# Four-way row-tiled score matmuls, block values by DMA, and tile-by-tile steps in a Trainium2 kernel of linear attention and mixture of experts

## The chip, the cores and the metric

The kernel runs on all 8 cores of one Trainium2 chip. The metric is the device time of the slowest core in microseconds (us). Each core works on its own: two cores share one of four batch sequences, both compute the dense layers for the whole sequence of 512 tokens, and each keeps half of the tokens for the last stage. No core waits for another.

## What is computed

Everything is float32. For each sequence of 512 tokens with 128 features:

```python
# block 0: norm, keys, values, a running softmax pool over tokens, norm, a signed linear map, norm
# block 1: four layers (L = 4, 16 heads of 8 features, chunked causal linear attention)
q, k, v = x @ Wq + bq, x @ Wk + bk, x @ Wv + bv
q, k = elu(q) + 1, elu(k) + 1
out = (q @ KV_before + tril(q @ k.T) @ v) / (q . Ksum + eps)      # per head
x = ln(x + out @ Wo + bo)
x = ln(x + gelu(x @ W1 + b1) @ W2 + b2)
# then a norm, and 8 experts: each takes the tokens with the highest gates, gelu MLP, weighted sum, norm
```

## The kernel before

**Units and loops.** Each sequence is cut into two groups of 256 tokens (`G = 2`, `T = 256`), and a group into two tiles of 128 tokens (`NT = 2`). The four layers times two groups are eight units. Each engine's program is written out by hand as a loop over `u` from 0 to 8 (L580 for TensorE, L800 for ScalarE, L1118 for VectorE, and one for GpSimd): loop `u` holds the attention of unit `u` and the feed-forward part (the MLP) of unit `u - 1`, which belongs to the other group. So the two groups take turns, and the order inside a loop is nothing but the order of the code. Engines meet by semaphores only (`wait_ge`). Loop 0 has no MLP and prepares keys and queries of unit 1 as well; loop 8 has the last MLP. After it come the experts.

**Attention of a unit.** TensorE projects keys (L396), values (L407) and queries (L401). VectorE makes `v_tm`, `kT` and `qT` from them, and the running sum `k_sum` (L1023). Chunks are of 32 tokens (`C = 32`), 8 per unit. The steps that the change touches:

- `keys_g`: the keys four times over, each time with only the heads of one of four classes kept. VectorE writes three (L1017), GpSimd the fourth (L1303).
- `queries_j`: the queries copied by ScalarE into a block form, four copies of 32 partitions each (L771), so that one full matmul makes the scores of four groups of heads at once.
- `scores(u, i)` (L435): four full 128x128x128 matmuls, into one bank each for `i = 0` and `i = 1`; `mask_scores` (L1043) applies the causal mask on VectorE.
- `v_blk`: values by ScalarE into a block form, four copies of 32 partitions (L765); `states(u)` (L423) multiplies them with the keys by token, and `prefix_states` (L1029, L1033, L1036) sums over chunks on VectorE.
- `values_g`: values spread by sixteen small copies, eight by GpSimd and eight by VectorE (L288).
- `denominators` (L442) on TensorE, then logarithm and exponential on ScalarE (L782, L786).
- `attend_before` (L455, 28 or 32 matmuls of 32x32) and `attend_within` (L465, 32 matmuls of 128x32), both into `o_ps`; `divide` (L1054) writes `attT`; `output` (L474) follows, and the residual sum `y1` (L1060).

**MLP of a unit.** Norm of `y1` (L889 to L897), transposes on TensorE (L483), `x1T` by ScalarE (L754), up-projection (L494), four gelus (L776) between two table loads (L825, L829), down-projection (L504), residual sum (L1072), norm, transposes (L513), `xT` by ScalarE (L796), which is the input of unit `u + 1`.

**keep_clock** (L332) are matmuls of the identity that nobody reads. **GpSimd** also makes the two-step residuals (L1326 to L1340), the product of queries and key sums (L1321), and in loops 0 and 1 three adds on whole rows (L1299, L1369, L1291). **SyncE** issues all loads at the start and the two stores at the end; in between its queue is empty.

## Time and profile before

| | us |
|---|---|
| median of 3 runs | 197.24 |
| lowest, highest | 196.69, 198.3 |
| the profiled execution | 198.12 |
| its span on the slowest core | 196.3 |
| its spans on all eight cores | 192.4, 193.0, 194.8, 192.2, 196.3, 193.5, 194.5, 192.5 |

The profile records one execution; the page is that of the slowest core, core 4. A span runs from a core's first to its last instruction, so the execution's own time has 1.8 us outside of it. PE is TensorE's matmuls, PEld its weight loads, DVE VectorE, ACT ScalarE, POOL GpSimd, SP SyncE. A float32 matmul leaves two records of each kind. "L435" is line 435 of the kernel before. A matmul's record includes its way through the array, so records overlap; how long a group takes is read from its first start to its last end.

### The profile page before, as it was taken

What the parts mean: (1) busy time and instruction counts of PE and PEld (TensorE: products, weight loads), DVE (VectorE), ACT (ScalarE), POOL (GpSimd) and SP (SyncE); (2) the same over time, 40 slices, a digit from 0 to 9 for tenths busy, and PEclk for the clock granted to TensorE, in tenths of its full rate; (3) what the DMA queues carried; (4) which work ended last, traced back from release to release, by engine and by line L of the source; (5) the groups of instructions that cost most, each with busy time, mean ns of one, the idle gap of its engine ahead of it and who ended that gap; (6) DMA issues with size and microseconds to landing.
All of it is one profiled execution on the core that took longest, in us unless ns stands there. A gap on an engine that the chain in (4) does not pass through costs nothing.

```text
span 196.3 us, 5371 instructions; the slowest of 8 cores (192.2 to 196.3 us)
## 1 busy us (share of the span) xinstructions
PE 166.8 (85%) x2110; PEld 146.4 (75%) x2110; DVE 149.1 (76%) x458; ACT 120.3 (61%) x266; POOL 76.1 (39%) x171
## 2 busy tenths in 40 slices
PE   6394779686879899899899899899899999999992
PEld 6263457576679688688688678688688899999982
DVE  2668737997595977987977987987988273799965
ACT  3253345435953995994995985985972744743453
POOL 7980001843832732722722812833810634100010
PEclk9858557999996999999999999999999999999999
DMA  3988839980000000000000000000000000000000
GB/s 99 254 239 200 277 109 319 275 252 9 2 3 3 0 0 5 0 3 3 0 3 3 0 2 3 5 0 3 5 0 3 0 3 0 2 3 0 0 3 27
DMA packets 7849, 10.40 MB, mean 53 GB/s; under 512 B 1168, under 2 KB 4624, under 8 KB 7696
## 3 DMA queue, kind: packets, MB, share of 16 engines
q1 hardware_dynamic: 7824, 10.06, 17.8%
q8 instruction: 17, 0.28, 0.6%
q14 instruction: 8, 0.07, 0.1%
HBM read 9.93 MB, written 0.13 MB: 51 GB/s over the span
## 4 chain that ended last, share of the span: by engine, by line
PE 40%; ACT 30%; DVE 20%; issue 4%; DMA 2%; POOL 1%; SPq 1%; DVEq 0%; ACTq 0%
PE bank L504 7%; PE bank L553 6%; ACT v_blk L765 6%; ACT queries_j L771 5%; PE bank L546 5%; ACT L825 5%; PE bank L332 4%; ACT hidden L776 3%; DVE values_g L288 3%; PE bank L396 3%; DVE bn L889 3%; PE bank L455 3%; PE bank L435 2%; DMA x_in<-in_x 2%; ACT x1T L754 2%
## 5 line engine op out<-in xcount | busy, mean ns | idle before, releaser
L332 PE MATMUL bank<-ident 128*128 128x128 f32 x172 | 27.2, 304 | 1.5 <-POOL ident L1253 1.5
L332 PEld LDWEIGHTS bank<-ident 128*128 128x128 f32 x172 | 25.1, 216 | 2.7 <-POOL ident L1253 1.5
L288 POOL COPY values_g<-v_tm 32x64 f32<-32x64 f32 x64 | 17.2, 269 | 5.4 <-POOL qk_sum L1321 2.0
L504 PEld LDWEIGHTS bank<-w,hidden 128*128 128x128 f32 x128 | 15.0, 191 | 5.8 <-ACT hidden L776 5.7
L435 PE MATMUL bank<-queries_j,keys_g 128*128 128x128 f32 x128 | 17.0, 276 | 2.3 <-ACT queries_j L771 1.8
L504 PE MATMUL bank<-w,hidden 128*128 128x128 f32 x128 | 16.5, 281 | 2.8 <-ACT hidden L776 2.8
L288 DVE COPY values_g<-v_tm 32x64 f32<-32x64 f32 x64 | 17.3, 270 | 2.0
L435 PEld LDWEIGHTS bank<-queries_j,keys_g 128*128 128x128 f32 x128 | 15.9, 191 | 3.2 <-issue 2.7
L862 ACT ACTIVATE hidden<-bank 128x512 f32<-128x512 f32 x16 | 9.5, 597 | 14.0 <-PE bank L546 14.0
L1326 POOL TENSOR_TENSOR res<-z,rows_l 128x256 f32<-128x256 f32 x8 | 6.4, 802 | 29.4 <-DVE z L897 29.4
L553 PE MATMUL bank<-we,hidden 128*128 128x128 f32 x128 | 17.1, 277 | 0.0
L668 ACT ACTIVATE lv<-mv,ln_eps 128x2 f32<-128x2 f32 (+1 forms) x24 | 7.1, 295 | 16.3 <-DVE mv L892 15.4
L546 PE MATMUL bank<-ownT,we 128*128 128x128 f32 x128 | 16.7, 276 | 0.0
L494 PE MATMUL bank<-x1T,w 128*128 128x256 f32 x64 | 15.9, 392 | 0.0
L553 PEld LDWEIGHTS bank<-we,hidden 128*128 128x128 f32 x128 | 15.6, 192 | 0.0
L546 PEld LDWEIGHTS bank<-ownT,we 128*128 128x128 f32 x128 | 15.4, 192 | 0.0
L1017 DVE TENSOR_SCALAR keys_g<-kT,same_g 128x256 f32<-128x256 f32 x24 | 14.2, 642 | 0.0
L1336 POOL TENSOR_TENSOR res<-z,rows_l 128x256 f32<-128x256 f32 x6 | 4.4, 728 | 25.0 <-DVE z L897 25.0
L494 PEld LDWEIGHTS bank<-x1T,w 128*128 128x128 f32 x64 | 11.5, 189 | 3.0 <-ACT x1T L754 1.5
L765 ACT ACTIVATE v_blk<-v_tm 32x256 f32<-32x256 f32 x32 | 13.1, 411 | 0.6
L771 ACT ACTIVATE queries_j<-qT 32x256 f32<-32x256 f32 x32 | 13.1, 410 | 0.6
L776 ACT ACTIVATE hidden<-bank,cols_l 128x256 f32<-128x256 f32 x32 | 12.7, 474 | 0.1
(192 smaller groups left out, 379.9 us busy)
## 6 DMA issues: line engine op xcount, KB each, us to landing
we<-in_we SPq DMA_DIRECT2D x1, 2048.0 KB, 11.7
rows_l<-in_rows_l SPq DMA_DIRECT2D x1, 1792.0 KB, 15.6
w<-in_w SPq DMA_DIRECT2D x1, 1024.0 KB, 15.9
w_qkv<-in_w_qkv SPq DMA_DIRECT2D x1, 768.0 KB, 10.4
x_in<-in_x SPq DMA_DIRECT2D x2, 128.0 KB, 3.3
w<-in_w SPq DMA_DIRECT2D x1, 256.0 KB, 3.6
w_o<-in_w_o SPq DMA_DIRECT2D x1, 256.0 KB, 16.2
rows<-in_rows SPq DMA_DIRECT2D x1, 192.0 KB, 15.9
```

What stands on the lines that cost most here:

```text
L288: return eng.tensor_copy(dst[:, :, r, :, g, :], src[:, :, :, g, :])
L332: pe.matmul(banks[bank][:, 0:128], ident[:, :], ident[:, :], start=True, stop=True)
L435: mm = pe.matmul(s_ps[i][:, k * 128:(k + 1) * 128], keys_g[:, u % 2, n, :, :], queries_j[:, u % 2, n, :, :], start=True, stop=True)
L494: mm = pe.matmul(h_ps[f], w_1[:, layer(u), f * 128:(f + 1) * 128], x1T[:, u % 2], start=True, stop=True)
L504: mm = pe.matmul(y2_ps[:, t * 128:(t + 1) * 128], hidden[:, u % 2, f, t * 128:(t + 1) * 128], w_2[:, layer(u), f, :], start=(f == 0 and t ...
L546: mm = pe.matmul(u_ps[i % 3][:, f * 128:(f + 1) * 128], we_1[:, e, f * 128:(f + 1) * 128], ownT[:, g, :], start=True, stop=True)
L553: mm = pe.matmul(y_ps(i), h_e[:, i % 4, f * 128:(f + 1) * 128], we_2[:, i % E, f, :], start=(f == 0), stop=(f == NF - 1))
L765: act.activation(v_blk[q, u % 2, :, r, :], v_tm[q, u % 2], ACT.Copy).then_inc(s_vb, 1)
L771: act.activation(queries_j[q, u % 2, :, j, :], qT[q, u % 2].rearrange("p (n c) -> p n c", c=C), ACT.Copy).then_inc(s_qj, 1)
L776: act.activation(hidden[:, u % 2, f], h_ps[f], ACT.Gelu, bias=cols_l[:, layer(u), 6 + f:7 + f])\
L825: act.preload_act_table_set(GELU)
L1017: dve.tensor_scalar(keys_g[:, u % 2, :, g, :], kT[:, u % 2].rearrange("p (n c) -> p n c", c=C), same_g[:, g:g + 1], None, ALU.mult).then_i ...
```

## The change

- **Scores by rows of 32.** `queries_j` is gone. `scores` has 16 matmuls for four chunks instead of 4: for each chunk one per set of 32 partitions, which multiplies 32 rows of `keys_g` (128 columns) with 32 columns of `qT`. The four sets write into four banks. One mask operation then reads all four banks.
- **Block values by DMA.** From unit 1 on, `v_blk` is written by four DMAs on SyncE's queue. Unit 0 still uses ScalarE.
- **By tile of 128 tokens.** The divide, the output, `y1` with its statistics, the transposes and ScalarE's part of both norms, and the up-projection go by tile, each with its own semaphore count.
- **Banks.** The eight banks are one tensor, and their contents are dealt out anew. Since scores share banks with queries, output, transposes and denominators, `scores` and `denominators` have new waits.
- **Order.** The fourth `keys_g` goes from GpSimd to VectorE. VectorE does the first norm ahead of the keys, the value copies in two fours around the first mask, and the prefix of the states behind them. On ScalarE the copy of keys to tokens stands between the third and the fourth gelu. On TensorE the states stand behind the first half of the down-projection, the denominators behind the states. Five keep-clock matmuls become two from loop 1 on (the loop 0 ones stay five), one at a loop's end goes, and so does the wait of `attend_before` for `y1`.

The core of the diff:

```diff
+        def block_values(sp, u):
+            sp.wait_ge(s_v, u + 1)
+            for r in range(RT):
+                q = slice(C * r, C * r + C)
+                sp.dma_start(v_blk[q, u % 2, :, r, :], v_tm[q, u % 2]).then_inc(q_blk[u % 2], 16)
...
             def scores(u, i):
-                pe.wait_ge(s_kg, 3 * (u + 1))
-                pe.wait_ge(s_kp, u + 1)
-                pe.wait_ge(s_qj, 4 * (u + 1))
-                if u == 0:
-                    pe.wait_ge(s_xT, G)
-                for k in range(4):
-                    n = 4 * i + k
-                    mm = pe.matmul(s_ps[i][:, k * 128:(k + 1) * 128], keys_g[:, u % 2, n, :, :],
-                                   queries_j[:, u % 2, n, :, :], start=True, stop=True)
+                if i:
+                    pe.wait_ge(s_p, 2 * u + 1)
+                    pe.wait_ge(s_ld, u + 1)
+                else:
+                    pe.wait_ge(s_kg, 4 * (u + 1))
+                    pe.wait_ge(s_q, u + 1)
+                    if u:
+                        pe.wait_ge(s_y1, NT * u)
+                        pe.wait_ge(s_x1T, NT * u)
+                    else:
+                        pe.wait_ge(s_xT, G)
+                for n in range(4 * i, 4 * i + 4):
+                    for j in range(4):
+                        q = slice(32 * j, 32 * j + 32)
+                        mm = pe.matmul(s_ps[:, j, n * C:(n + 1) * C], keys_g[q, u % 2, n, :, :],
+                                       qT[q, u % 2, n * C:(n + 1) * C], start=True, stop=True)
...
             def denominators(u):
                 pe.wait_ge(s_qk, u + 1)
-                pe.wait_ge(s_kv, u + 1)
+                pe.wait_ge(s_p, 2 * u + 1)
...
             def divide(u):
-                dve.tensor_tensor(attT[:, :], o_ps, inv_T[:, :], ALU.mult).then_inc(s_att, 1)
+                for t in range(NT):
+                    at = slice(t * 128, (t + 1) * 128)
+                    dve.tensor_tensor(attT[:, at], o_ps[:, at], inv_T[:, at], ALU.mult).then_inc(s_att, 1)
...
             def residual_sum1(u):
                 p = u % 2
-                dve.wait_ge(pe_wo, u + 1)
                 dve.wait_ge(s_res, u + 1)
-                dve.tensor_tensor(y1[:, p], tiles(wo_ps), res[:, group(u)], ALU.add).then_inc(s_y1, 1)
-                dve.wait_ge(s_y1, u + 1)
-                stats(y1[:, p], bn1[:, p], mv1[:, p], s_bn1, s_mv1, u + 1)
+                for t in range(NT):
+                    dve.wait_ge(pe_wo, NT * u + t + 1)
+                    dve.tensor_tensor(y1[:, p, t], wo_ps[t], res[:, group(u), t], ALU.add).then_inc(s_y1, 1)
+                    dve.wait_ge(s_y1, NT * u + t + 1)
+                    dve.bn_stats(bn1[:, p, t, :], y1[:, p, t, :]).then_inc(s_bn1, 1)
...
             def norm1_to_features(u):
-                act.wait_ge(pe_z1T, u + 1)
-                act.activation(x1T[:, u % 2], z1T_ps, ACT.Identity, bias=cols_l[:, layer(u), 3:4],
-                               scale=cols_l[:, layer(u), 2:3]).then_inc(s_x1T, 1)
+                for t in range(NT):
+                    act.wait_ge(pe_z1T, NT * u + t + 1)
+                    act.activation(x1T[:, u % 2, t * 128:(t + 1) * 128], z1T_ps[t], ACT.Identity,
+                                   bias=cols_l[:, layer(u), 3:4], scale=cols_l[:, layer(u), 2:3]).then_inc(s_x1T, 1)
```

Two pieces of ScalarE's program, loop 2 and on. The kernel before, from the copy of the last norm to the end of the gelus:

```order
L796 ACTIVATE xT<-bank,cols_l 128x256
L746 ACTIVATE k_exp<-bank,cols_l 128x256
L668 ACTIVATE lv<-mv,ln_eps 128x2
L670 ACTIVATE rs<-lv 128x2
L750 ACTIVATE q_exp<-bank,cols_l 128x256
L765 ACTIVATE v_blk<-v_tm 32x2x128 x4
L759 ACTIVATE keys_tm<-bank 128x256
L754 ACTIVATE x1T<-bank,cols_l 128x256
L771 ACTIVATE queries_j<-qT 32x8x32 x4
L825 ACT_TABLE_LOAD
L776 ACTIVATE hidden<-bank,cols_l 128x256 x4
```

The changed kernel, the same place:

```order
L813 ACTIVATE xT<-bank,cols_l 128x128 x2
L768 ACTIVATE k_exp<-bank,cols_l 128x256
L690 ACTIVATE lv<-mv,ln_eps 128x2
L692 ACTIVATE rs<-lv 128x2
L772 ACTIVATE q_exp<-bank,cols_l 128x256
L777 ACTIVATE x1T<-bank,cols_l 128x128 x2
L833 ACT_TABLE_LOAD
L792 ACTIVATE hidden<-bank,cols_l 128x256 x3
L782 ACTIVATE keys_tm<-bank 128x256
L792 ACTIVATE hidden<-bank,cols_l 128x256
```

The eight copies of 32 partitions are gone, `x1T` and `xT` are in two halves, and `keys_tm` has moved behind the third gelu.

VectorE, a middle loop with an even unit, between the first residual sum's statistics and the second residual sum. Before:

```order
L1010 TENSOR_TENSOR v_tm<-bank,rows_l 128x256
L996 TENSOR_SCALAR k_min<-k_exp 128x256
L998 SCALAR_TENSOR_TENSOR kT<-bank,bias_one,k_min 128x256
L897 TENSOR_SCALAR z<-y,mv,rs 128x128 x2
L1003 TENSOR_SCALAR q_min<-q_exp 128x256
L1005 SCALAR_TENSOR_TENSOR qT<-bank,bias_one,q_min 128x256
L1023 SCALAR_TENSOR_TENSOR k_sum<-ones,kT 128x256
L1017 TENSOR_SCALAR keys_g<-kT,same_g 128x8x32 x3
L1029 TENSOR_TENSOR kv<-bank,same_g_wide 128x256
L1036 SCALAR_TENSOR_TENSOR state<-scan_keep,kv 128x256
L288 COPY values_g<-v_tm 32x2x4x8 x8
L1043 TENSOR_TENSOR probs<-bank,causal 128x512
```

The changed kernel, the same stretch (`z` is the first norm, `probs` the masked scores):

```order
L907 TENSOR_SCALAR z<-y,mv,rs 128x128 x2
L1006 TENSOR_SCALAR k_min<-k_exp 128x256
L1008 SCALAR_TENSOR_TENSOR kT<-bank,bias_one,k_min 128x256
L1027 TENSOR_SCALAR keys_g<-kT,same_g 128x8x32 x4
L1013 TENSOR_SCALAR q_min<-q_exp 128x256
L1015 SCALAR_TENSOR_TENSOR qT<-bank,bias_one,q_min 128x256
L1033 SCALAR_TENSOR_TENSOR k_sum<-ones,kT 128x256
L288 COPY values_g<-v_tm 32x2x4x8 x4
L1054 TENSOR_TENSOR probs<-bank,causal 128x4x128
L288 COPY values_g<-v_tm 32x2x4x8 x4
L1039 TENSOR_TENSOR kv<-bank,same_g_wide 128x256
L1046 SCALAR_TENSOR_TENSOR state<-scan_keep,kv 128x256
```

The norm stands ahead of the keys, four key copies ahead of the queries, and four value copies directly behind the running sum of the keys; the states' prefix has moved from ahead of the first mask to behind it.

TensorE in loop 0, from the first score group to the states' use, with what each instruction waits for. Before:

```order
L435 MATMUL bank<-queries_j,keys_g 128x128 [waits s_qj,s_xT,s_kp,s_kg]
L435 MATMUL bank<-queries_j,keys_g 128x128 x3
L442 MATMUL bank<-qk_sum,same_head 128x256 [waits s_kv,s_qk]
L435 MATMUL bank<-queries_j,keys_g 128x128 [waits s_qj,s_xT,s_kp,s_kg]
L435 MATMUL bank<-queries_j,keys_g 128x128 x3
L396 MATMUL bank<-xT,w_qkv 128x256 [waits s_ktm,s_xT]
L455 MATMUL bank<-qT,state 32x32 [waits s_st]
```

The changed kernel (`s_p` counts masks, `s_ld` logarithms of denominators):

```order
L455 MATMUL bank<-qT,keys_g 128x32 [waits s_xT,s_q,s_kg]
L455 MATMUL bank<-qT,keys_g 128x32 x15
L462 MATMUL bank<-qk_sum,same_head 128x256 [waits s_p,s_qk]
L455 MATMUL bank<-qT,keys_g 128x32 [waits s_ld,s_p]
L455 MATMUL bank<-qT,keys_g 128x32 x15
```

The denominators now wait for the first mask, and the second score group for that mask and the logarithm; the keys of unit 1 and the states' use still stand behind it.

## Rows read from the trace of the kernel before

**Rows 1.** The page, slowest core: span, busy time of each engine, one load:
```profile
span 196.3 us, 5371 instructions; the slowest of 8 cores (192.2 to 196.3 us)
...
PE 166.8 (85%) x2110; PEld 146.4 (75%) x2110; DVE 149.1 (76%) x458; ACT 120.3 (61%) x266; POOL 76.1 (39%) x171
...
x_in<-in_x SPq DMA_DIRECT2D x2, 128.0 KB, 3.3
```

**Rows 2.** Spans and mean granted TensorE clock by core:
```profile
core 0: 192.4 us, clock 0.963
...
core 4: 196.3 us, clock 0.938
```

**Rows 3.** The chain of waits, 105.0 to 119.5 us (start, us, what):
```profile
110.31 0.42 ACT queries_j L771
...
115.86 0.89 PE bank L435 x8
116.75 1.12 PE bank L455 x64
117.87 0.69 PE bank L465 x50
```

**Rows 4.** Timeline of VectorE, 89.0 to 105.6 us (start, us, what, [idle before <-releaser]):
```profile
89.59 0.42 DVE L1054 TENSOR_TENSOR attT<-bank,inv_T 128x256 f32<-128x256 f32 x1 [0.34 <-PE bank L465]
90.82 0.42 DVE L1060 TENSOR_TENSOR y<-bank,res 128x256 f32<-128x256 f32 x1 [0.80 <-PE bank L474]
...
94.95 1.97 DVE L1017 TENSOR_SCALAR keys_g<-kT,same_g 128x256 f32<-128x256 f32 x3
...
98.08 1.95 DVE L288 COPY values_g<-v_tm 32x64 f32<-32x64 f32 x8
...
101.45 0.42 DVE L1072 TENSOR_TENSOR y<-bank,res 128x256 f32<-128x256 f32 x1 [0.70 <-PE bank L504]
...
104.04 0.42 DVE L1054 TENSOR_TENSOR attT<-bank,inv_T 128x256 f32<-128x256 f32 x1 [0.22 <-PE bank L465]
```

**Rows 5.** Timeline, VectorE and GpSimd in loops 0 and 1:
```profile
37.33 3.71 DVE L288 COPY values_g<-v_tm 32x64 f32<-32x64 f32 x8
...
38.28 0.79 POOL L1299 TENSOR_TENSOR res<-x,rows 128x256 f32<-128x256 f32 x1
...
41.07 1.29 DVE L1043 TENSOR_TENSOR probs<-bank,causal 128x512 f32<-128x512 f32 x2
...
43.00 0.41 DVE L1054 TENSOR_TENSOR attT<-bank,inv_T 128x256 f32<-128x256 f32 x1
...
43.33 1.00 DVE L1017 TENSOR_SCALAR keys_g<-kT,same_g 128x256 f32<-128x256 f32 x3
...
59.35 0.42 DVE L1054 TENSOR_TENSOR attT<-bank,inv_T 128x256 f32<-128x256 f32 x1
```

**Rows 6.** Timeline of TensorE in loops 0 and 1:
```profile
27.80 1.06 PE L396 MATMUL bank<-xT,w_qkv 128*128 128x256 f32 x2
...
38.27 0.60 PE L442 MATMUL bank<-qk_sum,same_head 128*128 128x256 f32 x2
...
58.81 0.46 PE L465 MATMUL bank<-probs,values_g 128*32 128x32 f32 x32 [1.03 <-DVE probs L1043]
59.20 0.60 PE L332 MATMUL bank<-ident 128*128 128x128 f32 x2
```

**Rows 7.** Single lines, TensorE: count, ns min/median/max, first and last start:
```profile
L572 PE MATMUL bank<-ffn,qk_sum x8: 251/251/272, 186.5 to 187.3; 32*128 32x8 f32 x8
L455 PE MATMUL bank<-qT,state x56: 220/221/243, 102.2 to 103.1; 32*32 32x32 f32 x56
```

**Rows 8.** Lines by form, ScalarE: xcount, busy us, mean ns:
```profile
L782 ACT ACTIVATE log_den<-bank,att_eps 128x256 f32<-128x256 f32 x8 | 3.8, 475 | 1.8 <-PE bank L442 1.7
...
L796 ACT ACTIVATE xT<-bank,cols_l 128x256 f32<-128x256 f32 x6 | 3.4, 564 | 9.2 <-PE bank L513 9.2
...
L881 ACT ACTIVATE probs<-bank,w_tok 128x128 f32<-128x128 f32 x8 | 2.2, 383 | 2.3 <-DVE w_tok L1213 2.3
```

More of the change, by code:

```diff
@@ L309, in _ @@
             sp.dma_start(we_2[:, :, :, :], a["we_2"].rearrange("e (f p) d -> p e f d", p=128)).then_inc(ld_e, 16)
+            for u in range(1, UNITS):
+                block_values(sp, u)
             o_v = out.rearrange("(g p) d -> g p d", p=128)
@@ L488, in mlp_up @@
                     pe.wait_ge(ld_1, 16)
-                pe.wait_ge(s_x1T, u + 1)
-                for f in fs:
-                    if u and f == 0:
-                        pe.wait_ge(s_y2, u)
-                        pe.wait_ge(s_xT, min(G + u, UNITS))
-                    mm = pe.matmul(h_ps[f], w_1[:, layer(u), f * 128:(f + 1) * 128], x1T[:, u % 2],
-                                   start=True, stop=True)
+                if u and fs[0] == 0:
+                    pe.wait_ge(s_y2, u)
+                for t in range(NT):
+                    pe.wait_ge(s_x1T, NT * u + t + 1)
+                    at = slice(t * 128, (t + 1) * 128)
+                    for f in fs:
+                        mm = pe.matmul(h_ps[f][:, at], w_1[:, layer(u), f * 128:(f + 1) * 128], x1T[:, u % 2, at],
+                                       start=True, stop=True)
                 mm.then_inc(pe_h, 1)
@@ L598, in _ @@
                     norm1_to_features(u - 1)
+                if u == 1:
+                    scores(u, 0)
                 if u == UNITS:
                     keep_clock(3)
[L601 removed]
+                if u == 0:
                     states(u)
[L603 to L604 removed]
+                    keep_clock(4, 2)
                     norm_to_features(5, 0).then_inc(p_x2, 1)
[L606 removed]
                 if u:
                     mlp_up(u - 1, (0, 1))
+                if 2 <= u < UNITS:
+                    keys_to_tokens(u)
+                if u:
                     mlp_up(u - 1, (2, 3))
[L610 to L613 removed]
+                if u < UNITS and u != 1:
+                    scores(u, 0)
                 if u:
                     mlp_down(u - 1, (0, 1))
[L616 to L617 removed]
+                    if u < UNITS:
+                        states(u)
+                if u < UNITS:
+                    denominators(u)
+                if u == UNITS:
+                    own_to_features(0)
+                if u:
                     mlp_down(u - 1, (2, 3))
@@ L827, in _ @@
                         gelu(u - 1, f)
+                        if f == 2 and u < UNITS:
+                            keys_to_tokens(u)
                 if 1 <= u < UNITS:
@@ L1015, in spread_keys @@
                 dve.wait_ge(s_k, u + 1)
-                for g in range(3):
+                for g in range(4):
                     dve.tensor_scalar(keys_g[:, u % 2, :, g, :], kT[:, u % 2].rearrange("p (n c) -> p n c", c=C),
```

177 lines of the change are left out of this document (76 added, 101 removed).

## The prediction

> **What bounds the kernel now.** I read the page first, then the cores, then the chain of waits of one loop in the middle, then each engine's timeline in that loop, and last loops 0 and 1, where the pipeline fills. On the slowest core TensorE is busy for 85% of the span, VectorE for 76%, ScalarE for 61% [rows 1]. These shares mix stages. The cores differ because of TensorE's clock: 192.4 us at a mean of 0.963, 196.3 us at 0.938 [rows 2]. In a loop of the middle the chain goes over ScalarE first (four block-value copies and four query copies, of 0.42 us each, are on it; one stands for all), and then over TensorE: second score group 0.89, states 1.12, values 0.69 [rows 3]. VectorE is not named there, yet it has little room: in the loop from one divide (89.59) to the next (104.04), 14.45 us, it is idle for 0.80 before the residual sum, 0.70 before the second one and 0.22 before the divide [rows 4], together 1.72. So it works for 12.73 of 14.45 us, and a change that frees ScalarE and TensorE can win 1.7 us of a loop at most, less what it gives to VectorE.
>
> **Copies on ScalarE.** Eight copies of 0.42 with 0.02 between them, 3.5 us per loop, go away: block values become four DMAs from SyncE's queue (idle in this stretch, nobody queues behind them but the output), queries are read in place. The DMAs' landing isn't in the trace for this shape; between 0 and some 7 us after the values are ready it costs nothing, since the matmuls that read them now stand behind the first half of the down-projection. The table load and the gelus then start some 3 us earlier in the loop. What is late next is VectorE.
>
> **Score matmuls.** A group was 4 full matmuls, 0.89 us on the chain (eight records). It becomes 16 of 32 rows, 128 columns and 32 moving columns, in two passes: 32 records. The nearest row with 32 rows and 128 columns starts eight records between 186.5 and 187.3, 0.115 us each, all on one set of rows [rows 7]. The nearest with four sets of rows in turn is the state matmul: 56 records in 0.9 us, so four of them take about 0.065 [rows 7]. From both: if four sets load beside each other, a round of four takes 0.115 for the load and about 0.035 for the rest, and a group 8 x 0.15 = 1.2 us; if loads hide behind matmuls, 0.9; if they go one after another, 32 x 0.115 = 3.7. I take 1.2, as the state rows do run four at a time. That is 0.3 more per group, beside VectorE's work, so it costs nothing in the middle loops up to about 0.5 per group.
>
> The Trainium skill, TensorE: Matmul & The Clock Gate, section LDWEIGHTS (loading the stationary operand), says that a load takes as long for 32 rows as for 128, because columns set it; by that rule, the trace agrees with 0.115 us at 32 rows. Read alone it gives the 3.7 us of the last case; its section Packing small matmuls — row/col tiling lets loads overlap only between different row groups, which here they are.
>
> **VectorE's work in a middle loop.** Each term against the 12.73. The fourth masked key copy comes over from GpSimd. Three took 1.97 beside GpSimd's adds [rows 4], 1.00 where it was idle [rows 5]; four now take between 1.33 and 2.6, and as they stand earlier, beside only the end of GpSimd's residual, I take 1.67: 0.3 less than before. The divide and the first residual sum are cut in two. Two halves of a 0.42 us operation come to about 0.5 with their overlap, and each sum now waits for its own half: +0.28 together. Eight value copies took 1.95 [rows 4], but 3.71 in loop 0, where three GpSimd adds (0.79 the first) ran beside them and held them up [rows 5]. The first four now start just as GpSimd's product of queries and key sums does (it waits for the same k_sum): one such hold-up, +0.55, between 0 and 1.8. Sum +0.53, 13.26 us of work. The Trainium skill, Advanced Engine Details and Errata, VectorE Performance Modes, states that GpSimd and VectorE share the second SBUF port and block each other there; by that rule, the trace agrees (3.71 against 1.95).
>
> The idle time: the first residual sum now waits for half a divide and one tile of output, 0.38 instead of 0.80; the first norm stands ahead of the keys and waits for ScalarE's two small steps, 0.15; the wait for gelu and down-projection is gone, as they are done 2 us earlier; the last wait, second mask to divide, stays 0.22. Together 0.75. So 13.26 + 0.75 = 14.0 us, 0.44 less than 14.45. In every second loop one more VectorE operation (the carried state) and a shorter idle time before leave less; I take 0.35 as the mean. Loops 2 to 7: 6 x 0.35 = **-2.1 us**. Bounds: +1.7 per loop with both contentions at their worst, -1.3 with neither.
>
> **Steps by tile on ScalarE.** Two halves of x1T or xT cost 0.38 each against 0.56 for the whole [rows 8]: 0.1 to 0.2 more, beside an earlier start on the first tile, about nothing. The tail after loop 7 gains from the tile-wise divide and output: **-0.2 us**.
>
> **Loop 0.** Here the new order costs. Before, both score groups were ready early and the two masks ran back to back (1.29 at 41.07), the divide at 43.00 [rows 5]: 1.93 us from first mask to divide. Now the denominators wait for the first mask, the second score group waits for the logarithm of the denominators, and behind it in TensorE's order stand the next unit's keys, the states and the values. The new way: mask 0.69, denominators 0.60 [rows 6], logarithm 0.48 [rows 8], scores 1.2, keys 0.45, states 0.9 [rows 7], values with their drain 0.9, handovers 0.35: 5.6. That is 3.65 more; the fourth key copy ahead of it and one more value copy behind GpSimd's adds give 0.4. **+4.0 us.** And TensorE, which had the second score group, keys and states to do in this time, now stands idle from the end of the first group (38.3 before [rows 6], so some 38.7 now) until the mask ends (41.07 + 0.4 + 0.69 = 42.2). After 1.03 idle and mostly small matmuls its keep-clock matmuls on core 4 took 0.60 for two [rows 6], and at the low level (1.2 GHz) a 256-column projection takes 1.06, at the high one (2.4 GHz) 0.60 [rows 6]. I take it that 3.5 us of idle brings the low level: denominators +0.46, scores +1.2, keys +0.45, then it recovers: **+2.0 us**, between 0 and 3.5.
>
> **Loop 1** (43.00 to 59.35 [rows 5]) had the eight copies bare on the chain: 3.5 us go. Back come the fourth key copy and the cut operations (0.6), and 1.6, because first scores now stand behind x1T and the second ones behind the table load and the logarithm. **-1.3 us.**
>
> **Sum.** 4.0 + 2.0 - 1.3 - 2.1 - 0.2 = +2.4. The profiled execution took 198.12 us (span 196.3 plus 1.8 outside), 0.88 over the median of 197.24. So 200.5 for it, **199.6 us** against the median. This kernel's measurement tells about 1% from no change.
>
> **Rivals.**
> (A) TensorE keeps the high level in loop 0. For: on cores 0 and 4 alike most waits of about 1 us leave no trace. Against: no wait of before in this stretch is as long. 197.6 us, no change.
> (B) The middle loops shrink to some 13.3 us, because GpSimd's operations fall between VectorE's and not on them; then 6 x 1.1 instead of 6 x 0.35. For: VectorE's uncontended rows. Against: qk_sum waits for the very operation that comes ahead of the copies. 195.1, with (A) 193: faster. It decides once four key copies take under 1.4 and eight value copies under 2.0.
> (C) The low level comes in middle loops as well: second scores, states, a wait for the mask and values make 3.4 us without one full-size matmul, and two keep-clock matmuls that followed them are gone. For: the 0.60 row after such a stretch on core 4. Against: middle loops of before never show it, with 1.7 us of such work. A core with such falls lost 196.3 - 192.4 = 3.9 us [rows 2]: 203.5, slower.
> (D) Loads of different rows go one after another: 2.5 more per group, 5 per loop, some 4 after slack, over eight loops: about 230. The state rows speak against it.
> (E) The change does not do what it says, say the DMAs land too late: by my account the matmuls that read them now come some 6 us after the values are ready, so issue and landing would have to take longer than that; the nearest load shown by the page, `x_in`, landed in 3.3 us [rows 1].
>
> **How the numbers follow.** Forecast 0.33 (own range 198 to 202), A 0.22, B 0.18, C 0.20, D 0.05, E 0.02. Faster by over 1% is B and a little: 0.20. Within 1% is A and the forecast's lower edge: 0.28. Slower by over 1%: 0.52. Range: from 194 (B) to 206 (C with a heavier fall).
>
> **What would show it.** Right: first divide at about 49 instead of 43; TensorE idle before the denominators of loop 0; the granted clock below 1.0 there on all cores; score groups of 1.2 us; middle loops of 14.0 to 14.3 with VectorE idle for under 0.9. Wrong: loops of 13.5 or less, score groups over 2 us, or a TensorE clock of 1.0 throughout.

## The result and the profile after

The changed kernel takes 203.46 us (median of 4 runs, 202.42 to 203.98) where the kernel before takes 197.23 on the same chip: a ratio of 1.030, interval 1.024 to 1.036. Forecast were 199.6 us against 197.24, or +1.2%. The sign is right and 203.46 lies in the range; the size is not: of the 6.2 us the forecast has 2.4.

The page of the slowest core, now core 1, to read beside [rows 1]. Queue 8 brings instructions (count of packets, MB, share of time); the page of before has `q8 instruction: 17`.

```profile
span 202.3 us, 6149 instructions; the slowest of 8 cores (196.9 to 202.3 us)
...
PE 171.1 (85%) x2506; PEld 150.0 (74%) x2506; DVE 151.5 (75%) x482; ACT 99.8 (49%) x220; POOL 67.3 (33%) x161
...
q8 instruction: 20, 0.33, 0.7%
```

ScalarE lost 20 us, as meant. TensorE and its loads have 792 records more in all, for the same products.

I cut every core's span at its first divide of each loop (the row of [rows 5]) and take the mean over eight cores:

| part | before | after | difference | forecast |
|---|---|---|---|---|
| start to divide of loop 0 | 41.0 | 46.8 | +5.8 | +6.0 |
| loop 1 | 16.35 | 16.04 | -0.3 | -1.3 |
| loops 2 to 4 | 43.75 | 42.1 | -1.65 | -1.05 |
| loops 5 to 7 | 43.6 | 44.8 | +1.2 | -1.05 |
| last divide to the end | 48.95 | 49.7 | +0.7 | -0.2 |
| span | 193.65 | 199.4 | +5.7 | +2.4 |

**Loop 0**, the timeline of core 1 after (TensorE, VectorE, ScalarE):

```profile
36.95 1.39 PE L455 MATMUL bank<-qT,keys_g 32*128 32x32 f32 x32 [0.56 <-ACT xT L736]
...
40.63 0.69 DVE L1054 TENSOR_TENSOR probs<-bank,causal 128x512 f32<-128x512 f32 x1
41.47 1.19 PE L462 MATMUL bank<-qk_sum,same_head 128*128 128x256 f32 x2 [3.12 <-DVE probs L1054]
42.70 0.47 ACT L798 ACTIVATE log_den<-bank,att_eps 128x256 f32<-128x256 f32 x1 [5.89 <-PE bank L462]
...
43.31 1.93 PE L455 MATMUL bank<-qT,keys_g 32*128 32x32 f32 x32 [0.66 <-ACT log_den L798]
45.17 1.22 PE L406 MATMUL bank<-xT,w_qkv 128*128 128x256 f32 x2
...
47.34 1.08 PE L483 MATMUL bank<-probs,values_g 128*32 128x32 f32 x64
...
48.49 0.49 DVE L1067 TENSOR_TENSOR attT<-bank,inv_T 128x128 f32<-128x128 f32 x2 [0.74 <-PE bank L483]
```

From first mask to divide are 7.9 us where [rows 5] had 1.9. TensorE stands idle for 3.12 us, and what follows runs slowly: denominators 1.19 where [rows 6] had 0.60. The granted clock says why; windows of core 1 give the busy time of PE, PEld, DVE, ACT and POOL, then PEclk, DMA share and GB/s, first of after:

```profile
36.00:42.00 6.00, 2.31 (x35) 1.94 (x36) 5.00 (x11) 0.38 (x1) 3.99 (x8) 0.63 0.99 308
42.00:48.00 6.00, 5.34 (x140) 3.94 (x142) 1.47 (x3) 1.36 (x3) 0.00 (x0) 0.50 0.33 101
```

then of the kernel before:

```profile
36.00:42.00 6.00, 5.23 (x146) 4.61 (x145) 5.83 (x14) 1.67 (x4) 2.39 (x3) 1.00 0.96 276
42.00:48.00 6.00, 3.53 (x41) 2.94 (x39) 2.58 (x9) 4.66 (x13) 3.19 (x6) 1.00 0.24 78
```

0.50 is the level of 1.2 GHz, 1.00 that of 2.4. All eight cores of after have the low level here. It does not come from the long wait, as two narrower windows of core 1 after show:

```profile
36.95:37.60 0.65, 0.65 (x24) 0.65 (x25) 0.56 (x4) 0.00 (x0) 0.49 (x3) 1.00 0.88 337
37.60:38.35 0.75, 0.74 (x16) 0.61 (x12) 0.69 (x3) 0.00 (x0) 0.71 (x1) 0.50 1.04 352
```

The clock falls at 37.6 us, inside the first score group; the wait begins at 38.3. On seven cores the fall lies inside this group, on core 7 it comes 0.16 us behind its end. The kernel before has waits of the same length ahead of its full-size score matmuls (0.94 and 0.57 us on core 1, where after has 1.06 and 0.56), and no core of it falls here.

**A middle loop** of core 1 after, VectorE, beside [rows 4]:

```profile
93.66 0.29 DVE L1074 TENSOR_TENSOR y<-bank,res 128x128 f32<-128x128 f32 x1 [0.45 <-PE bank L493]
...
96.98 1.61 DVE L1027 TENSOR_SCALAR keys_g<-kT,same_g 128x256 f32<-128x256 f32 x4
...
99.94 1.25 DVE L288 COPY values_g<-v_tm 32x64 f32<-32x64 f32 x4
...
101.95 0.92 DVE L288 COPY values_g<-v_tm 32x64 f32<-32x64 f32 x4
```

Four key copies 1.61 (forecast 1.67), value copies 2.17 (2.5), the wait before the sum 0.45 (0.38). The same stretch on TensorE has no idle row:

```profile
99.41 1.09 PE L455 MATMUL bank<-qT,keys_g 32*128 32x32 f32 x32
100.43 1.16 PE L522 MATMUL bank<-w,hidden 128*128 128x128 f32 x8
101.52 0.64 PE L436 MATMUL bank<-v_blk,keys_tm 128*32 128x128 f32 x16
102.10 0.70 PE L462 MATMUL bank<-qk_sum,same_head 128*128 128x256 f32 x2
102.63 1.05 PE L522 MATMUL bank<-w,hidden 128*128 128x128 f32 x8
103.62 1.09 PE L455 MATMUL bank<-qT,keys_g 32*128 32x32 f32 x32
104.64 1.07 PE L473 MATMUL bank<-qT,state 32*32 32x32 f32 x56
```

The values follow at 105.82, 0.14 behind VectorE's second mask. A score group takes 1.02 from its start to the next row's (forecast 1.2, before 0.89). Loops 2 to 4 take 13.90, 14.21 and 13.89 us (forecast 14.0).

**Loops 5 to 7** are the same work and longer: 15.00, 14.33 and 15.31 us on this core. TensorE's timeline there:

```profile
121.25 0.32 PE L483 MATMUL bank<-probs,values_g 128*32 128x32 f32 x12 [0.29 <-issue]
...
149.35 0.48 PE L483 MATMUL bank<-probs,values_g 128*32 128x32 f32 x35 [0.30 <-DVE probs L1054]
150.55 0.65 PE L483 MATMUL bank<-probs,values_g 128*32 128x32 f32 x29 [0.72 <-issue]
151.59 1.22 PE L493 MATMUL bank<-w_o,attT 128*128 128x128 f32 x4 [0.39 <-DVE attT L1067]
152.61 4.97 PE L342 MATMUL bank<-ident 128*128 128x128 f32 x24
```

In the middle of a run of 64 records that wait for nothing TensorE stops, put down to "issue", and goes on. It does so with 12 left in loop 5, 16 in loop 6 and 29 in loop 7, on every core that shows the stop at all; no core of the kernel before has one in its loops. Six cores have one more, of 0.3 to 0.6 us, in the transposes at the start of loop 5. Counted from the program's start, these are matmul records 1349, 1600, 1852 and 2103 of 2506: 251 to 252 apart, and as many weight loads, so some 503 records from one stop to the next. After the one in loop 7 this core's 24 keep-clock records take 4.97 us. On cores 2 to 5 the tail is 48.7 us, as on most cores before; on cores 0, 1 and 6 it is 51.05, on core 7 it is 49.6.

### The profile page after: what moved, and what is told of

It is laid out like the page before. It is cut to its first block, busy times and chain, and to the rows that moved or that the text cites. A ratio compares the mean times of both kernels' runs of the same rounds, so it can differ in the third digit from the quotient of the medians.

```text
span 202.3 us, 6149 instructions; the slowest of 8 cores (196.9 to 202.3 us)
## 1 busy us (share of the span) xinstructions
PE 171.1 (85%) x2506; PEld 150.0 (74%) x2506; DVE 151.5 (75%) x482; ACT 99.8 (49%) x220; POOL 67.3 (33%) x161
## 4 chain that ended last, share of the span: by engine, by line
PE 44%; DVE 35%; ACT 9%; issue 6%; DMA 3%; POOL 1%; SPq 1%; DVEq 0%; ACTq 0%
DVE values_g L288 6%; PE bank L570 5%; PE bank L563 5%; DVE keys_g L1027 4%; PE bank L342 4%; PE bank L455 4%; PE bank L522 4%; PE bank L483 4%; DVE probs L1054 3%; DVE bn L899 3%; PE bank L512 3%; DMA x_in<-in_x 3%; PE bank L406 3%; DVE z L907 2%; ACT xT L813 2%
## 5 line engine op out<-in xcount | busy, mean ns | idle before, releaser
L342 PE MATMUL bank<-ident 128*128 128x128 f32 x120 | 21.1, 331 | 1.5 <-POOL ident L1275 1.5
L342 PEld LDWEIGHTS bank<-ident 128*128 128x128 f32 x120 | 20.3, 246 | 2.3 <-POOL ident L1275 1.5
L455 PEld LDWEIGHTS bank<-qT,keys_g 32*128 32x128 f32 x512 | 17.1, 197 | 5.6 <-issue 4.7
L455 PE MATMUL bank<-qT,keys_g 32*128 32x32 f32 x512 | 18.6, 283 | 2.7 <-ACT x1T L777 0.7
L512 PE MATMUL bank<-x1T,w 128*128 128x128 f32 x128 | 17.2, 280 | 2.7 <-ACT x1T L777 2.7
L1339 POOL TENSOR_TENSOR res<-z,rows_l 128x256 f32<-128x256 f32 x8 | 6.4, 804 | 36.6 <-DVE z L907 36.6
L512 PEld LDWEIGHTS bank<-x1T,w 128*128 128x128 f32 x128 | 15.4, 191 | 3.7 <-issue 3.6
L1334 POOL TENSOR_TENSOR qk_sum<-qT,k_sum 128x256 f32<-128x256 f32 x8 | 5.8, 724 | 34.3 <-DVE k_sum L1033 34.3
L288 POOL COPY values_g<-v_tm 32x64 f32<-32x64 f32 x64 | 15.1, 236 | 4.5
L1054 DVE TENSOR_TENSOR probs<-bank,causal 128x512 f32<-128x512 f32 x16 | 10.8, 677 | 4.2 <-PE bank L455 4.0
L1027 DVE TENSOR_SCALAR keys_g<-kT,same_g 128x256 f32<-128x256 f32 x32 | 12.4, 450 | 0.2
```

Of the source, the lines that this page charges most:

```text
L288: return eng.tensor_copy(dst[:, :, r, :, g, :], src[:, :, :, g, :])
L342: pe.matmul(banks[bank][:, 0:128], ident[:, :], ident[:, :], start=True, stop=True)
L455: mm = pe.matmul(s_ps[:, j, n * C:(n + 1) * C], keys_g[q, u % 2, n, :, :], qT[q, u % 2, n * C:(n + 1) * C], start=True, stop=True)
L512: mm = pe.matmul(h_ps[f][:, at], w_1[:, layer(u), f * 128:(f + 1) * 128], x1T[:, u % 2, at], start=True, stop=True)
L1027: dve.tensor_scalar(keys_g[:, u % 2, :, g, :], kT[:, u % 2].rearrange("p (n c) -> p n c", c=C), same_g[:, g:g + 1], None, ALU.mult).then_i ...
L1054: dve.tensor_tensor(probs[:, u % 2, :, cols], s_ps[:, :, cols], causal[:, :, :], ALU.mult)\
```

## The experiments

My theory after the result: loop 0's order and clock cost what was forecast, and most of the rest is TensorE waiting for its own instructions. They come in blocks; when the tiny matmuls run through a block faster than the next one arrives, the engine stops at the block's edge. In all experiments "loop" is the time from divide to divide. The kernel before took 196.36 to 196.88 us beside them.

**e1: fewer records ahead of the loops.** Keep-clock matmuls of the start and of loops 0 and 1 are four times as wide and fewer: 36 records fewer on each of TensorE's two lists. Most replacements read like these:

```diff
-            keep_clock(8, 3)
+            keep_clock_wide(2, 3)
...
-                    keep_clock(8)
+                    keep_clock_wide(2, 3)
```

> Theory (instruction fetch): TensorE's program came 256 instructions at a time; in loops 4 to 7 of the changed kernel it waits 0.3 to 0.9 us in the values matmuls for nothing that the profile names, at a place that moves back by 5 to 12 matmul records a loop. This kernel does the same keep-clock work with 72 fewer instructions ahead of loop 2 (four 128-column matmuls become one of 512 columns), so the place moves 36 records on, behind the values. Then the waits go, loops 5 to 7 take 13.9 to 14.3 us instead of 14.3 to 15.3, no core has the slow tail of 51 us, and the time falls from 203.5 to about 199.5 us. Rival (these loops are longer because of VectorE, GpSimd or the DMAs): the waits stay where they are in time, and the time stays at 203 +- 1 us.

Measured: 199.98 us, ratio 1.017 (1.011 to 1.022). No stop is left in loops 1 to 7 on any core, loops 5 to 7 take 14.20, 13.97 and 14.23 on all eight, and the tail's keep-clock records are fast again; core 1:

```profile
147.69 0.75 PE L488 MATMUL bank<-probs,values_g 128*32 128x32 f32 x64 [0.30 <-DVE probs L1063]
148.84 0.71 PE L498 MATMUL bank<-w_o,attT 128*128 128x128 f32 x4 [0.40 <-DVE attT L1076]
149.39 2.84 PE L342 MATMUL bank<-ident 128*128 128x128 f32 x24
```

Nothing in those loops was edited. Set beside e1 record by record, core 0 of the changed kernel falls behind by 0.5, 0.6 and 0.9 us at the three stops; over all cores loops 5 to 7 give back 2.35 us in the mean. In loop 0 two cores now stop in the values (1.92 and 0.70 us, 61 left): the edge has moved there.

**e2: loop 0 in another order.** Denominators ahead of the first scores, keys of unit 1 and the products with the state ahead of the second ones; the count of instructions stays.

```diff
+                if u == 0:
+                    denominators(0)
                 if u < UNITS and u != 1:
                     scores(u, 0)
+                if u == 0:
+                    pe.wait_ge(s_kv, 1)
+                    project_keys(1)
+                    attend_before(0)
```

> Theory (order of loop 0): the denominators of unit 0 now stand ahead of its first score group, and the keys of unit 1 and the state matmuls of unit 0 ahead of the second group; nothing else differs, no instruction is added. The first divide then comes 4 us earlier (about 42.5 instead of 46.5 on most cores), and the time falls by 4 to about 199.5 us. Rival (VectorE's copies beside GpSimd's adds are what makes loop 0 long): the divide moves by under 1 us and the time stays within 1 us of 203.5.

Measured: 199.39 us, ratio 1.014 (1.010 to 1.018). The divide of loop 0 comes at 43.6 in the mean, 3.2 earlier, and in the mean over the cores all of the gain is there. The stops stay at the very matmuls of the changed kernel (12, 16, 29 left), though all of it runs 3 us earlier: what they hang on is the place in the list of instructions, not the time.

**e3: hold the clock in loop 0's wait** with seven wide matmuls.

```diff
+                if u == 0:
+                    keep_clock_wide(7, 7)
```

> Theory (clock in loop 0): seven keep-clock matmuls of 512 columns fill the 3 us for which TensorE waits in loop 0 for the first mask; the order stays. If the low clock after this wait costs 2 us, the second score group takes 1.1 instead of 1.9, the keys of unit 1 0.7 instead of 1.2, and the first divide comes 1.5 to 2.5 us earlier. Rival (the chain alone, not the clock): the divide moves by under 0.5 us. 28 more instructions come ahead of the later loops, so the fetch waits should come 14 records earlier in the program, and may grow; only the time up to loop 3 is read.

Measured: 208.31 us, ratio 1.062 (1.054 to 1.070). A miss: the filling took longer than the wait, 6.28 us on core 3, where the clock stayed high, and more where it was low, as on core 1 from before they began:

```profile
37.40 8.83 PE L346 MATMUL bank<-ident 128*128 128x512 f32 x14
```

The divide came at 49.5 in the mean, 2.7 later. Yet the run prices the low clock, since behind the filling the level is high and the order of TensorE's work is the same; core 0, denominators to divide:

```profile
44.94:49.64 4.70, 4.04 (x158) 3.22 (x156) 1.47 (x3) 1.36 (x3) 0.00 (x0) 1.00 0.01 3
```

4.70 us on seven of eight cores, where the changed kernel takes 7.02 on all eight (41.47 to 48.49 above): 2.3 us for the clock, forecast 2.0. Further, the run shifts TensorE's list by 14 records, and the stops moved by exactly that within the loops; core 0:

```profile
122.79 0.58 PE L488 MATMUL bank<-probs,values_g 128*32 128x32 f32 x26 [0.33 <-issue]
137.96 0.45 PE L488 MATMUL bank<-probs,values_g 128*32 128x32 f32 x30 [0.35 <-issue]
153.03 0.70 PE L488 MATMUL bank<-probs,values_g 128*32 128x32 f32 x43 [0.76 <-issue]
```

12, 16 and 29 left have become 26, 30 and 43; loops 3 and 4 stop too, with 9 and 13. Counted from the start they are records 1600, 1852 and 2103 again, and 1097 and 1349.

**e4: e1 and e2 together** (both diffs).

> Both edits of e1_wide and e2_order0 together. Theory: they add up, 203.5 - 4 - 4 = about 195.5 us, so below the kernel before (197.2). Rival (both shorten the same thing, or the middle loops lose what loop 0 gains): 199 us or more.

Measured: 197.61 us, ratio 1.003 (0.999 to 1.006). By the ratios the two gains add up: 1.030 less 0.013 and 0.016 is 1.001. The sum of 195.5 was missed because I had taken 4 us for each, and they gave 2.7 and 3.2. The second scores still stand behind the first mask, at 1.93 us on core 1, which e5 changes.

**e5: e4, with both score groups of loop 0 ahead of the masks.**

```diff
-                    pe.wait_ge(s_p, 2 * u + 1)
+                    if u:
+                        pe.wait_ge(s_p, 2 * u + 1)
...
                     scores(u, 0)
                 if u == 0:
+                    scores(0, 1)
...
-                dve.wait_ge(pe_s, 2 * u + i + 1)
+                dve.wait_ge(pe_s, 2 * u + i + 1 if u else 2)
```

> The order0-and-wide kernel (197.61 us) with one more edit: in loop 0 both score groups are issued ahead of the first mask, the second no longer behind it (the first mask waits for both groups). In that kernel core 1 ran mask 38.52, second scores 39.26 (1.93), mask 41.26, values 42.10, divide 43.53; the kernel before has divide(0) of core 1 at 39.92. Theory (the rest of the loss sits in loop 0, in the second score group behind the first mask, which runs at the low clock): masks follow one another from 38.5, divide(0) at about 41, 2.5 us earlier, TensorE's clock falls less, loops 2 to 7 stay at 13.9 to 14.2: 195.1 us, faster than the kernel before by 0.9%. Rival (the instruction fetch of TensorE binds loop 0 too: the stall of 0.36 us in the values of core 0 grows, since the same instructions are wanted sooner): divide(0) at 42.5 to 43, 197 us. Rival (the loads at the start or value copies of VectorE bind): divide(0) not before 43, no change from 197.6.

Measured: 197.33 us, ratio 1.000 (0.996 to 1.004): the time of the first rival, and its cause. On core 1 the divide comes at 42.87. On six others TensorE stops in loop 0's values for 1.6 to 4.1 us; core 7:

```profile
41.08 0.32 PE L491 MATMUL bank<-probs,values_g 128*32 128x32 f32 x4 [0.98 <-DVE probs L1072]
45.50 1.07 PE L491 MATMUL bank<-probs,values_g 128*32 128x32 f32 x60 [4.10 <-issue]
```

The DMA view from 34 to 50 us shows what is different between the two cores (40 slices of 0.4 us). Core 7's engines carry weights until about 44:

```profile
DMA  9989979999997999999999976633110010000000
```

Core 1's were done by 39:

```profile
DMA  8999999994320000000000100000000000011203
```

The block's own path is in the trace. On all eight cores TensorE passes record 90, one block of 126 matmuls ahead of the stop at record 216, at 35.4 to 36.6 us. The next packet of queue 8, of 16 KB, starts at 37.55 on core 1, and at 39.5 to 42.9 on the six that stop (core 7: 42.87); each of these goes on 2.5 to 2.7 us after it.

**e6: by tile, but waiting for both tiles** (on e1's kernel). Each wait for tile t became one for both tiles, ahead of the loop, in output, first sum, the transposes of the first norm, ScalarE's copies behind the transposes of both norms, and the up-projection.

```diff
                 for t in range(NT):
-                    pe.wait_ge(s_att, NT * u + t + 1)
+                    pe.wait_ge(s_att, NT * (u + 1))
```

> The wide kernel (199.98 us, whose loops 2 to 7 are 13.90 to 14.23) with the same instructions by tile of 128 tokens, but every waiter waits for both tiles: attention output, first sum and norm statistics, both transposes, their ScalarE copies, up-projection. Theory (my forecast's term for the work by tile: it is what makes loops 2 to 7 shorter than before's 14.50): each loop gets back what overlap there was, one attT tile (0.24), one output pair (0.3), one x1T half (0.35) and one xT half (0.35): about +1.0 a loop, loops near 15.1, 207 us. Rival (the shorter loops come from the scores and the missing query copies on ScalarE, work by tile hides nothing since TensorE is busy anyway): loops within 0.2 of 14.08, 200 to 201 us.

Measured: 217.47 us, ratio 1.104 (1.096 to 1.113). The shortest loops are 14.66 and 14.78, 0.6 to 0.8 over e1's; others take 16.2 to 19.5 at a low clock, with waits of 0.8 to 1.0 us for z and x1T in each. So in this order of work the overlap between tiles is worth 0.6 to 0.8 a loop at the full clock, less than the 1.0 that I gave it, and what makes its loss dear is the clock.

**e7: four matmuls in a row on one set of rows** (on e1's kernel).

```diff
-                for n in range(4 * i, 4 * i + 4):
-                    for j in range(4):
+                for j in range(4):
+                    for n in range(4 * i, 4 * i + 4):
```

> The wide kernel with the score group's two loops exchanged: four matmuls in a row on the same 32 rows before the next set of rows, instead of one set after another. Theory of rival D of the prediction (different row sets overlap, matmuls and loads on one row set do not): a group of 32 goes from 1.09 us to about 1.9 to 3.7, two groups a loop on TensorE, +1.6 to 5 a loop, 213 us or more. Theory that row sets do not overlap at all here and 1.09 us is simply 64 instructions' issue rate (34 ns each): group unchanged, 200 us.

Measured: 227.16 us, ratio 1.152 (1.143 to 1.160). The group, core 1:

```profile
92.93 2.47 PE L460 MATMUL bank<-qT,keys_g 32*128 32x32 f32 x32
```

2.40 us from its start to that of the next group, 0.075 a record, where e1 and the changed kernel have 1.02, 0.032 a record. So different row sets do load and run beside each other. One thing was changed with it: each row set writes to a bank of its own, so four matmuls in a row now write to one bank. That the values matmuls, all in one bank (in four sets of partitions), take about 0.011 us a record speaks against the bank as the cause, but it was not tried apart. Without the order of j inside n the kernel would pay 1.4 us more per group, about half of rival D's 2.5. The Trainium skill (TensorE: Matmul & The Clock Gate, Part 3: Packing small matmuls — row/col tiling) says that a load is pulled ahead only when its row group differs from those in flight; by that rule, the trace agrees with a factor of 2.35.

**e8: VectorE spared** (on e1's kernel). From loop 1 on six of VectorE's eight value copies are left out, so two sets of values are not spread.

```diff
+                    if u and k % 4:
+                        continue
```

> The wide kernel, where from loop 1 on VectorE leaves out six of its eight copies of values (2.17 us a loop to 0.6; the last two value sets are then not those of the reference). Theory VectorE bounds the middle loops (my forecast's middle loop of 14.0 was a sum over VectorE): each of loops 1 to 7 shorter by 1.0 to 1.6, 190 to 193 us. Rival (TensorE bounds them: it has no idle row between the up-projection and the values): loops shorter by under 0.2, 199 to 200 us.

Measured: 198.07 us, ratio 1.007 (1.004 to 1.011). Loops of 13.72 and 13.85 instead of 13.90 and 14.21: some 1.6 us less of VectorE's work (six eighths of 2.17) in a loop gives 0.2 to 0.35. VectorE, through its second mask, holds back at most that much of a middle loop; it does not bound them.

**e9: e5, with the block's edge moved.** Twenty matmul records more at the start, in waits, as small keep-clock matmuls; in each of loops 1 to 7 two records fewer.

```diff
-            keep_clock_wide(2, 3)
+            keep_clock(8, 3)
...
-            keep_clock(2, 5)
+            keep_clock(6, 5)
```

> e5's kernel (197.33 us; loop 0's values stalled 1.6 to 4.1 us on six cores with 60 of 64 matmuls left, none on core 1, whose divide(0) was at 42.87) with the instruction stream moved: 10 more small keep-clock matmuls (20 records) at the start, where TensorE waits anyway (idle rows of 1.77, 2.43 us), one pair of records fewer in each loop from 2 on and in loop 1. Theory (TensorE's instructions come in blocks of 256; the block is asked for when the one before is begun, and waits behind the loads of weights): the boundary falls 20 records earlier, ahead of the values, and the block before it is begun at the state matmuls at about 32 instead of at the first scores at 36.6, so it is asked for 4 to 5 us earlier: no stall of over 1 us in loop 0, divide(0) at 41 to 43.5 on all cores; in loops 5 to 7 the boundary stays outside the values or within the last 5: loops at 14.2 / 14.0 / 14.2 to 14.5; 195 us. Rival (the wait is for something else in loop 0, a weight or the copies of values): divide(0) stays at 43 to 46.5 on six cores, 197.3.

Measured: 195.42 us, ratio 0.994 (0.991 to 0.996), faster than the kernel before. No stop is left on any core, and the divide of loop 0 comes at 40.8 to 43.4. Core 7, where 4.10 us had been lost:

```profile
42.09 1.08 PE L491 MATMUL bank<-probs,values_g 128*32 128x32 f32 x64
```

Queue 8's packet now starts at 34.8 to 37.8 us, and TensorE needs it at 38.3 to 41.8. Against e5 this is 1.3 us by the ratios, 1.9 by the medians, and the gain is in loop 0, for twenty records of work that nobody needs.

**e10: one part of the change alone.** The kernel before, with block values by DMA and the states behind the up-projection, from loop 1 on.

```diff
+            for u in range(1, UNITS):
+                block_values_dma(sp, u)
...
-                if u < UNITS:
+                if u == 0:
                     states(u)
...
                     mlp_up(u - 1, (2, 3))
+                    if u < UNITS:
+                        states(u)
...
-                    block_values(u)
+                    if u == 0:
+                        block_values(u)
```

> The kernel before with one part of the change alone: block values from loop 1 on by DMA from SyncE instead of ScalarE's copies, and the states behind the up-projection. Theory (this part alone hides: ScalarE is 55% busy and off the path, the DMA lands 1.9 us after its issue, ahead of the states by over 3 us): loops 1 to 7 within 0.15 of 14.50, 196.4 to 197.4 us. Rival (the states behind the up-projection delay kv, the scan on VectorE and with it the products with the state before): +0.3 to +0.8 a loop, 199 to 202 us. Rival (ScalarE free of 1.7 us of copies gives the feature copies earlier): -0.3 a loop, 194.8 us.

Measured: 194.11 us, ratio 0.988 (0.983 to 0.994): the second rival, and more of it, but for loop 1, which is 1.2 us longer; none of the three had that. Loops 2 to 6 take 13.73 to 13.93, loop 1 17.5. The chain of waits of a middle loop, core 1, has left ScalarE; one engine fills it:

```profile
93.10 1.09 PE bank L448 x8
94.19 0.43 PE bank L455 x2
94.62 1.78 PE bank L517 x16
96.41 0.89 PE bank L448 x8
97.30 1.00 PE bank L468 x56
98.30 0.80 PE bank L478 x64
```

ScalarE's four copies stood ahead of x1T; without them the up-projection of core 1 starts 5.09 us after the divide instead of 6.01, and 0.7 of that reach the next divide. This part by itself brings loops 2 to 6 to or below those of the whole change (13.90 to 14.21 in e1). Its two halves, the DMAs and the place of the states, were not run apart.

**e11: the edge moved back.** e5's kernel with 36 records at the start, in waits, nothing thinned in the loops.

```diff
+            keep_clock(4, 3)
...
-            keep_clock(2, 5)
+            keep_clock(10, 5)
```

> e5's kernel with 18 small keep-clock matmuls (36 records) put in at the start, in waits of TensorE, and nothing thinned in the loops: as many matmuls ahead of loops 2 to 7 as in the changed kernel itself. Theory (the stalls of loops 5 to 7 hang on where the 256-instruction boundaries fall, and on nothing else): loop 0 as in e9 (divide(0) at 41 to 43.5), but the stalls come back at the same matmuls as in the changed kernel, with 12, 16 and 29 of 64 values matmuls left in loops 5, 6 and 7, and loops 5 to 7 take 1.2 to 2.5 us more in all than e9's 42.4: 197 to 198 us. Rival (the stalls came from the low clock or lateness of loop 0): loops 5 to 7 as in e9, 195.4.

Measured: 197.72 us, ratio 1.008 (1.005 to 1.011). Loop 0 as in e9 (divide at 39.8 to 42.5), and the stops are back in loops 5 to 7, with 11, 16 and 28 left, at records 1601, 1852 and 2104; core 1:

```profile
129.03 0.33 PE L492 MATMUL bank<-probs,values_g 128*32 128x32 f32 x16 [0.52 <-issue]
143.97 0.45 PE L492 MATMUL bank<-probs,values_g 128*32 128x32 f32 x28 [0.63 <-issue]
```

Loops 5 to 7 take 43.5 to 45.5 us by core instead of the 42.4 of e9 and of e5, 2.2 more in the mean. Against e5 nothing but the 36 records at the start differs. Some cores lose time there with no idle row of "issue" in the list, as core 7 in loops 5 and 6; single gaps are too short for a row.

**e12: e10 from loop 2 on**, loop 1 as before.

```diff
-            for u in range(1, UNITS):
+            for u in range(2, UNITS):
```

> The kernel before with block values by DMA and the states behind the up-projection only from loop 2 on; loops 0 and 1 as before. e10 (from loop 1 on) had loop 1 at 17.50 against 16.35, since its states stood behind an up-projection that met late weights (the eight matmuls 3.44 us, the states 50.82 instead of 47.44), and loops 2 to 6 at 13.73 to 13.92 against 14.43 to 14.57. Theory: loop 1 back at 16.35, the others kept: 1.15 us less than e10's 194.11, 193.0 us. Rival (loop 1's gain is given back at loop 2, which then starts with more to catch up): 193.8 to 194.3.

Measured: 193.09 us, ratio 0.982 (0.979 to 0.985). Loop 1 is back at 16.3 on every core. This is the best of all versions: a part of the change, where the whole has 1.030.

## Why the prediction was wrong in size

**Loop 0, +6.0: right in the number, the clock partly by luck.** +5.8. The order costs about as said, 4.0: TensorE is idle for 3.12 us, and e2 gives 3.2 back. The low clock costs 2.3 us (e3), forecast 2.0. But the step "3.5 us of idle brings the low level" is refuted: the level fell during the score group ahead of the wait. e5, e9 and e11 have no such wait, and all their cores have the low level in loop 0; before, e10 and e12, with full-size score matmuls, have none there. So the fall goes with the row-tiled scores; what in them brings it was not tried. Rival A (the clock stays high) is out: the windows show 0.50. e9 comes to 42.0 in the mean, 1.0 above the kernel before.

**Loop 1, -1.3: wrong size, -0.3.** The copies do go, and the down-projection of loop 1 starts 9.2 us after the divide instead of 10.4. But behind it TensorE now has states, denominators, the second scores and the products with the state before the values, in one unbroken run. I had priced these by waits of ScalarE and VectorE, where TensorE's own order sets the end.

**Loops 2 to 4, -0.35 each: near in the number, wrong in the reason.** -0.5 each. The step "what is late next is VectorE" is refuted by e8 and the unbroken TensorE rows. That the sum over VectorE's operations gave 14.0 is luck: TensorE's unbroken run needs about the same. Rival B goes with it: its signs were four key copies under 1.4 and value copies under 2.0, and they took 1.61 and 2.17; and with VectorE spared 1.6 us, no loop goes under 13.7.

**Loops 5 to 7, -1.05: wrong sign, +1.2. This is the step that failed.** The forecast gave all middle loops one price, and counted records only as TensorE's time (score groups of 1.2). It did not ask who delivers them. Score groups went from 8 to 32 records, so the run from the second scores to the last values has 152 to 160 on each of the two lists and is over in 3 us (103.62 to 106.6 on core 1). That the stops sit at fixed places of the list is shown (e2, e3, e11), and so is their price in these loops: 2.35 us against e1, 2.2 in e11 against e5.

**Tail, -0.2: wrong, +0.7.** Three cores have a low clock for long after the stop of loop 7, a fourth for less; without the stops (e4) seven of eight cores have a tail of 48.7. That a stop brings the level down is likely, as the cores with the longest stop (0.72 to 0.75) are those three, but e1's tails still range from 48.6 to 50.

**Rivals C, D, E.** C named 203.5, which is where the kernel is, by another way: in loops 2 to 4 the clock stays high on seven of eight cores. At the start of loop 7 it is low on three cores (from 134 to 135 us) and at its end on four, but e1, without the stops, has no low level in loops 5 to 7. D is out (e7 is how it looks). E is out: the DMAs land after 1.9 us.

The missed terms add up: 1.0 in loop 1, 2.25 in loops 5 to 7, 0.9 in the tail, less 0.6 in loops 2 to 4 and 0.2 in loop 0 come to 3.3, the difference between +2.4 and +5.7.

What stays open: row-tiled scores and work by tile were not run one without the other, so how the 2.3 us between e9 and e12 divide is not shown. That a block waits for its packet is read from the packets' times in e5 and e9; that the weight loads are what holds the packet back rests on the DMA views of two cores, as no run moved the loads.

## What to carry to other kernels

Cutting matmuls into row tiles cost TensorE little here when neighbours used different rows (1.02 us a group instead of 0.89), but each tile is two pairs of records, and the low clock of loop 0 came with it: count the records against how fast they can be delivered, above all where a dense run meets busy DMA queues, and look for "issue" inside a run that waits for nothing. If such a stop sits at the same matmul on all cores, shift the list (fewer or even more instructions ahead of it) before changing anything else. Run the parts of a compound change one by one: here one of them, kept out of loop 1, was worth 1.8%, and the rest hid it.

## What the runs showed that was not expected

TensorE's list is delivered in pieces. Its matmul and load records are 4220 before, 4940 in e1 and 5012 after, and queue 8 brings 17, 19 and 20 packets of 16 KB: one for 248 to 260 records. The Trainium skill (Advanced Engine Details and Errata, section ISA Cache) says that a line of this store is 16 KB or 256 instructions; by that rule, the trace agrees: 5012 divided by 256 is 19.6, and two stops are some 503 records apart, two lines. An estimate from this page and the stops: a line holds about 126 matmuls with their loads, so an edge falls every 126 matmul records, and only those in the dense run show. The run of 152 to 160 can hold two edges, and the line behind the second is then asked for within the run itself; the run of before, 8 + 64 + 64, hardly can. Wherever a stop was found, in any run, the matmuls go on 2.2 to 3.0 us after a packet of queue 8 starts, and that is 2.7 to 3.6 us after the edge before it (after, e2, e11), where 126 records of the run take 2.4 to 2.7. The DMA view of core 1 after, 147 to 154 us, has instruction packets alone, at about 147.6 and 151.6 (slices of 0.175 us):

```profile
DMA  0005100000000000000000000050000000000000
...
q8 instruction: 2, 0.03, 2.6%
```

Record 1977, one line ahead of loop 7's stop, ran at 147.0, 0.6 us ahead of the first of them; the stop ends at 150.55, 2.9 us behind it.

A small operation of VectorE can be held up by an addition of GpSimd for as long as that lasts: in loop 1 after, the carried state's addition stood beside GpSimd's shift; core 1:

```profile
59.95 1.37 DVE L1043 TENSOR_TENSOR kv<-kv,state 128x32 f32<-128x32 f32 x1
59.97 1.28 POOL L1312 TENSOR_TENSOR shift<-rows_l 128x512 f32<-128x512 f32 x1
```

The same operation takes 0.22 us in the later loops, where GpSimd is idle beside it. But it takes 0.22 us on six other cores in loop 1 too, where the shift starts 0.02 to 0.03 us after it just as here. So this is no fixed price; what made core 1 different is not shown.
